# Attention plus quantized feed-forward on one core: side products at the ends of key tiles, the down product in two pieces, an earlier copy of the finished sum

## The diff under test

The transposes of the finished sum (`N`) go from the middle of the third key tile to an end (in step `g` = 2 from chunk 1 on: to the middle of the second). The places of `k`, `q`, `v` and of the turned hidden tiles `hT` change. `down` becomes two products of two row tiles each, at the ends of two different tiles, with two copies `y_out`. The copy `o_out` of the finished sum comes behind the second exponential of the first key tile, after the middle side product if there is one, and no longer behind the fourth. On VectorE the two `p_upper` follow the new places; on GpSimd `p_norm` goes behind `x_one`.

```diff
@@ misc
-            if kt == 2 and at == 0 and i > 0:
+            if here == ((2, 1, 0) if g == 2 and c > 0 else (g, 2, 1)) and i > 0:
                 return ("N", i - 1)
             if c + 2 < NCH:
-                places = ((0, 4, 0), (0, 6, 0), (0, 7, 0), (1, 0, 0)) if c == 0 else ((0, 0, 1), (0, 1, 1), (0, 3, 1), (0, 7, 1))
+                places = ((0, 4, 0), (0, 6, 0), (0, 7, 0), (1, 0, 0)) if c == 0 else ((0, 0, 1), (0, 3, 1), (0, 5, 1), (1, 0, 1))
                 if here in places:
                     return (("pT", "k", "q", "v")[places.index(here)], c + 2)
...
             if c >= 2:
-                places = ((1, 3, 1), (1, 4, 1), (1, 6, 1))
+                places = ((0, 7, 1), (1, 1, 1), (1, 4, 1))
                 if here in places:
                     return ("hT", c - 2, places.index(here))
-                if here == (1, 7, 1):
-                    return ("down", c - 2)
+                places = ((1, 6, 1), (2, 0, 1))
+                if here in places:
+                    return ("down", c - 2, places.index(here))
@@ TensorE
-            def down(f):
+            def down(f, h):
+                ps = free(("down", f, h))
+                pe.wait_ge(s_emp, RN[("hT", f, FT - 1)] + 1)
+                narrow(ps, f, range(2 * h, 2 * h + 2)).then_inc(s_full, 1)
+
+            def down_all(f):
                 ps = free(("down", f))
                 pe.wait_ge(s_emp, RN[("hT", f, FT - 1)] + 1)
                 narrow(ps, f, range(QT)).then_inc(s_full, 1)
@@ ScalarE
-            def y_out(f):
-                ps = full(("down", f))
+            def y_out(f, h):
+                ps = full(("down", f, h))
                 need(act, s_res, f)
-                put(y0[:, :, :].rearrange("p t d -> p (t d)"), ps[:, :]).then_inc(s_emp, 1)
+                put(y0[:, 2 * h:2 * h + 2, :].rearrange("p t d -> p (t d)"), ps[:, 0:2 * P]).then_inc(s_emp, 1)
@@
                         nc.scalar.activation(prob[:, kt % 2, head(i, kt, idx), :], ps[:, :], ACT.Exp, scale=SCALE).then_inc(s_emp, 1)
-                        if kt == 0 and idx == NR - 1 and i > 0:
-                            o_out(i - 1)
                         if idx % 2 == 1 and misc(i, kt, idx // 2):
                             others(misc(i, kt, idx // 2))
+                        if kt == 0 and idx == 1 and i > 0:
+                            o_out(i - 1)
@@ GpSimd
-                if c >= 1 and c + 3 < NCH:
-                    p_norm(c + 3)
...
                 if c >= 1:
                     x_one(f)
+                    if c + 3 < NCH:
+                        p_norm(c + 3)
                     x_normed(f)
@@ VectorE, side
-                    if here == (0, 3, 1):
+                    if here == (0, 5, 0):
                         p_upper(cc, 1)
-                    if here == (0, 5, 0):
+                    if here == (0, 6, 1):
                         p_upper(cc, 0)
```

More of the change, by code:

```diff
@@ L681, in others @@
                 elif key[0] == "down":
-                    down(key[1])
+                    down(key[1], key[2])
             for i in range(STEPS - 1):
@@ L729, in _ @@
             x_turn(("T2", LAST, 1), e_xq, 2, range(2, 4))
-            down(LAST - 1)
+            down_all(LAST - 1)
             gate_up(LAST, 2)
@@ L871, in others @@
                 elif key[0] == "down":
-                    y_out(key[1])
+                    y_out(key[1], key[2])
             def o_out(i):
@@ L945, in _ @@
             x_out(1)
-            y_out(LAST - 1)
+            flat(("down", LAST - 1), y0[:, :, :].rearrange("p t d -> p (t d)"), (s_res, LAST - 1))
             tanh_of(LAST, 2)
@@ L1005, in final @@
             def final(f):
-                pool.wait_ge(s_emp, RN[("down", f)] + 1)
+                pool.wait_ge(s_emp, RN[("down", f, 1) if f < LAST - 1 else ("down", f)] + 1)
                 need(pool, s_out, 16 * f)
```

## The computation

```python
mod = (silu(c) @ wmod).reshape(4, 6, 1, 128)          # sa, ca, ga, sb, cb, gb
h = layernorm(x) * (1 + ca) + sa
q, k, v = heads(h @ Wq.T), heads(h @ Wk.T + bk), heads(h @ Wv.T)
attn = softmax(q k^T / sqrt(8)) v
x = x + ga * (attn @ Wo.T + bo)
h = layernorm(x) * (1 + cb) + sb
gate, up = fp4_linear(h, w_gate), fp4_linear(h, w_up)
out = x + gb * fp4_linear(silu(gate) * up, w_down)
```

## The kernel as it stood

| | before |
|---|---|
| time, median of 3 (range) | 903.81 us (903.59 to 903.99) |
| profiled execution: time / span | 904.05 / 902.3 us |
| TensorE matmul busy | 831.8 us (92%) |
| VectorE busy | 755.2 us (84%) |
| ScalarE busy | 658.4 us (73%) |
| GpSimd busy | 361.5 us (40%) |
| mean granted TensorE clock | 0.961 of full speed |

### One profiled run, no edit

The page is one execution under the profiler, slowest core; times in us unless marked ns, Lnnn a source line. Parts: engine busy times, 40 slices in busy tenths (PEclk is TensorE's granted clock), DMA queues, the critical chain, the costliest instruction groups (busy, mean ns, idle before and its releaser), DMA issues.

```text
span 902.3 us, 14117 instructions
## 1 busy us (share of the span) xinstructions
PE 831.8 (92%) x5050; PEld 336.9 (37%) x5050; DVE 755.2 (84%) x1017; ACT 658.4 (73%) x1304; POOL 361.5 (40%) x370
## 2 busy tenths in 40 slices
PE   5599899999999999999999999999999999999975
PEld 3243333333333433344333433344333433334444
DVE  6497997888898789987898789887898889895776
ACT  6016677878878788877878788777877787787841
POOL 2001153153583627634583627534581528433000
PEclk9559999999999999999999999999999999999976
DMA  3910300041113001041113001041110000000000
GB/s 112 272 34 2 118 24 13 25 130 48 36 48 106 25 2 37 13 129 48 48 49 106 13 1 37 14 129 36 48 48 13 13 19 19 13 2 1 25 1 23
DMA packets 33228, 42.53 MB, mean 47 GB/s; under 512 B 3908, under 2 KB 18696, under 8 KB 33160
## 3 DMA queue, kind: packets, MB, share of 16 engines
q1 hardware_dynamic: 33160, 41.65, 15.8%
HBM read 22.24 MB, written 18.87 MB: 46 GB/s over the span
## 4 chain that ended last, share of the span: by engine, by line
PE 72%; DVE 17%; ACT 6%; issue 3%; DMA 1%; SPq 0%; POOL 0%; DVEq 0%; POOLq 0%; ACTq 0%
PE ring L504 27%; PE o_ps L411 24%; DVE nm L1235 10%; PE ring L411 9%; PE ring L408 5%; ACT prob L911 5%; PE mx L467 4%; ACT osb L752 1%; PE mx L411 1%; DMA kparts<-prob 1%; PE ring L528 1%; DVE hsc L1335 1%; DMA kop<-kparts 0%; DVE hmax L1330 0%; DVE qop L1178 0%
## 5 line engine op out<-in xcount | busy, mean ns | idle before, releaser
L1235 DVE TENSOR_REDUCE nm<-mx 128x1 f32<-128x1024 f32 x512 | 613.3, 1215 | 113.3 <-PE mx L467 107.7
L911 ACT ACTIVATE prob<-ring 128x512 f32<-128x512 f32 x992 | 529.3, 602 | 115.8 <-PE ring L504 111.5
L467 PE MATMUL mx<-kop,qop 62*128 62x512 f32 x1024 | 397.0, 466 | 17.7 <-DMA kop<-kparts 8.7
L504 PE MATMUL ring<-qop,kop 64*128 64x512 f32 x992 | 373.3, 452 | 15.1 <-ACT prob L911 12.7
L411 PE MATMUL o_ps<-prob,vst 128*9 128x512 f32 (+1 forms) x2112 | 270.1, 583 | 12.5 <-ACT osb L752 11.2
L504 PEld LDWEIGHTS ring<-qop,kop 64*128 64x128 f32 x992 | 162.7, 185 | 278.2 <-ACT prob L911 233.6
L467 PEld LDWEIGHTS mx<-kop,qop 62*128 62x128 f32 x1024 | 170.6, 191 | 52.3 <-DVE nm L1235 36.2
L411 PEld LDWEIGHTS o_ps<-prob,vst 128*9 128x9 f32 x2112 | 32.2, 88 | 88.9 <-ACT prob L911 49.2
L1072 POOL TENSOR_TENSOR attn<-nsb,rden 128x128 f32<-128x128 f32 x31 | 12.7, 409 | 128.2 <-DVE rden L1250 128.2
L1085 POOL TENSOR_SCALAR tg<-gc 128x352 f32<-128x352 f32 x24 | 33.3, 1388 | 20.2 <-DVE gc L1343 20.2
L752 ACT ACTIVATE shift<-ring 32x128 f32<-32x128 f32 x32 | 8.6, 267 | 41.5 <-PE ring L408 41.1
(11 more groups left out here) (178 smaller groups left out, 789.5 us busy)
## 6 DMA issues: line engine op xcount, KB each, us to landing
qop<-qparts SPq DMA_DIRECT2D x64, 128.0 KB, 3.8
kop<-kparts SPq DMA_DIRECT2D x32, 256.0 KB, 3.9
kparts<-parts SPq DMA_DIRECT2D x14, 512.0 KB, 3.6
qparts<-parts SPq DMA_DIRECT2D x14, 512.0 KB, 4.7
xin<-in_L_attn_x SPq DMA_DIRECT2D x8, 256.0 KB, 3.3
qop<-shift SPq DMA_DIRECT2D x128, 4.0 KB
xres<-in_L_attn_x SPq DMA_DIRECT2D x8, 256.0 KB, 2.8
out<-res SPq DMA_DIRECT2D x7, 256.0 KB, 2.6
```

Of the source, the lines that this page charges most:

```text
L467: last = nc.tensor.matmul(mxbank(("mx", u))[:, half * 512:(half + 1) * 512], qop[rows, 2 * g + v, q * P:(q + 1) * P].bitcast(F32R), kop[ro ...
L504: nc.tensor.matmul(free(("st", i, kt, idx))[:, :], kop[at:at + SROWS, 2 * g + r // 2, kt * P:(kt + 1) * P].bitcast(F32R), qop[at:at + SROW ...
L911: nc.scalar.activation(prob[:, kt % 2, head(i, kt, idx), :], ps[:, :], ACT.Exp, scale=SCALE).then_inc(s_emp, 1)
L1235: v.tensor_reduce(nm[:, j % 2, col:col + 1], mxbank(("mx", u))[:, :], AX_X, ALU.max, negate=True).then_inc(s_mxe, 1)
```

## Forecast, written ahead of the run

TensorE was taken as the bound, working almost without a gap, so only small waits between its groups could go. The terms 6.5 + 2.5 + 1 = 10 us took 903.8 to 893.8 us, range 887 to 902.

## Measured

New time over old: 0.9851, so faster.

| | before | changed |
|---|---|---|
| time, median (range) | 903.8 us (903.59 to 903.99) | 890.31 us (890.14 to 890.88) |
| ratio | | 0.9851, 95% interval 0.9837 to 0.9866 |
| span of the profiled execution | 902.3 us | 889.2 us |

The change saves 13.5 us, 1.5%. The profiled execution of the changed kernel took 890.88 us, 0.57 above the median; so what is read from its trace comes out about half a microsecond smaller than a difference of medians, 13.1 us in the spans. In the experiments the kernel before was measured again, at 903.64 us, and savings there are counted from that; the changed kernel was not, and 890.31 stands for it. First the page of the changed kernel: busy times, and of the costliest groups (busy, mean ns of one | idle before, releaser) the two that show the difference.

A forecast was written before the change was run, and what follows sets the result against it.

The forecast's parts named there:

- the term for the copy and the filled first tiles: First key tile of each step: earlier copy and closing side products cut 9.6 us of waits, 6.5 us gained.
- The rival of the prediction: Copy between second and third exponential stalls three-bank ring in 31 steps, 3 us more, 907 us; chance of slower 0.08.
- The transposes of the finished sum, from middle to end: Tiles holding these transposes: the move gains 0.07 to 0.1 us each in some 27 steps, 2.5 us.
- Down in two pieces: Down product of 2.94 us: two 1.5 us pieces each hide about 0.1 more under the exponentials, 1 us.

## Review

### Why the prediction was right in direction and range, and short by 3.5 us

The measured change is 903.8 to 890.3 us; 893.8 was predicted, with a range of 887 to 902.

**The main cause: the first key tile of each step.** A key tile is counted here from the start of one weighted sum to that of the next. Before, the step's first weighted sum could not start until ScalarE, after four exponentials, had copied the finished sum out of the same bank. Such a tile took 3.23 us whether or not it held a small side product, against 2.65 bare and 3.08 with a small side product elsewhere. That idle time is gone in the changed kernel (1.5 us before weighted sums in place of 12.5), and in two ways that overlap. With the early copy alone the kernel took 895.6 us, 8.1 us less than before (903.6 in that round): sixteen empty first tiles fell from 3.23 to 2.74. With all the rest of the change and the copy left behind the fourth exponential it took 893.8 us: eleven of these tiles now hold the product for v or half of down, the longest side products, which outlast the late copy's wait. A first tile with v takes 3.39 us with the late copy and with the early one, exactly as v costs in an ordinary tile. So under the new places the early copy adds 3.5 us by the medians (3.1 by the intervals), not 8.1. By the intervals: the eleven filled tiles give 11 x (3.23 - 2.65) = 6.4 us, the five left empty 5 x 0.49 = 2.4, the eleven with short side products 0.7, two tiles of chunk 0 0.2; together 9.7. The prediction had every first tile end in a side product; from chunk 1 on five stay empty, and there the whole gain is the early copy's.

The Trainium skill (PSUM — Partial Sum Buffer, PSUM bank collisions raise a hardware error) tells one to guard PSUM by bank and quadrant, so the wait itself has to stay while there is one bank for the sum. No run here drops it or gives the sum a second bank.

**The step that was mis-sized** is the term for the copy and the filled first tiles: 6.5 us were counted, 9.7 measured by the intervals. The prediction took 9.6 us of waits from the profile and deducted about a third, because the copy "holds the third exponential up by some tenths". It does so hardly at all, by 0.09 us. Before, ScalarE stood idle for 0.49 us at that very place, waiting for the third score product while TensorE did the weighted sum, and with the early copy an empty first tile ends up only 0.09 us over a bare one. The rival of the prediction, that the 0.6 us copy would stall the ring in full and make the kernel slower (907 us), falls with the same number.

**The transposes of the finished sum, from middle to end:** 2.5 us predicted, 2.7 measured (with them put back in the middle the kernel took 893.0 us). The match is luck, for it hides errors that cancel. Each move is worth 0.155 us (3.23 to 3.08), not 0.07 to 0.1, and it happens in 23 tiles, not in some 27; that is 3.6 us. In step 3 of six chunks 1.0 us is given back; VectorE was busy 14.86 of 14.93 us there, which points to it as what sets the pace. In step 2 the move is neutral. For a tile with four transposes at its end the prediction took 3.15 us, read from one such tile on the chain (with `hT`), whose row for the closing weighted sum starts at 502.49; the timeline has the same sum at 502.42, and the tile takes 3.08. The first tile's 3.16 us is short by the same 0.07: it took 3.23.

**Down in two pieces:** 1 us predicted. The cut itself is worth 2.53 - 1.18 - 1.19 = 0.16 us a chunk (each a tile's interval less the 2.65 of a bare one), 1.0 in six, as predicted. With the product put back in one piece at the end of a step the kernel took 892.9 us, 2.5 us more. The intervals place 1.9 of it: the 1.0 of the cut, 0.5 because a first tile is empty again (2.74 us against the bare 2.65), and 0.4 in the seventh tile of step 1, which takes 2.71 when bare. The other 0.6 us is scatter between executions. ScalarE's wait of 2.0 us for the whole product looks like a cost and was none: the tile after it was no longer than usual.

**Sum by intervals:** 9.7 + 3.6 - 1.0 + 1.0 = 13.3 us, and 13.0 are measured. The difference fits in one bare tile of chunk 0, 0.24 us longer in the changed kernel, which took from 3.71 to 3.97 us over the six traces. The new places of `k`, `q` and `hT` and the new order on VectorE and GpSimd were not run alone; this sum leaves nothing for them, and `k`, `q` and `hT` cost as much at their new places as at the old ones.

That TensorE was the bound was right, but its busy share could not say how much was to be had. The Trainium skill (Trainium Kernel Development and Optimization, Performance Expectations) calls matmul busy time a bad metric for the distance from the roofline, as products are pipelined. The traces agree: busy time went from 831.8 to 833.2 us while the span fell by 13.1.

### What to carry to other kernels

Where one engine sets the pace, use an event that recurs on it once per tile as a clock and make a table of the interval by what the tile holds; a tile that costs the same with and without extra work has a free slot, and a side product at least as long as its wait belongs there. Take the intervals from the timeline and not from the chain. Two repairs of the same bubble do not add up: here the early copy alone was worth 8.1 us, all the rest of the change 9.8, and both together 13.5. Before counting what an engine saves in a stretch, look whether a second engine is already full in it.

### What the runs showed of the hardware that was not expected

ScalarE's 0.60 us read of the finished sum between two exponentials cost the kernel only 0.09 us a step, since it fell into the 0.49 us in which ScalarE waited for the next score product. Four transposes of 0.6 us cost 0.43 us at the end of a tile and 0.58 in its middle: at the end TensorE does them in the time in which a bare tile has a wait of 0.2 us for an exponential, and that wait is gone; in the middle the wait is still there (0.21 us), and the third exponential starts 2.1 us after the weighted sum instead of 1.5.
